# Moving the output product, the B products and some sums between the slots of a selective scan

**Profile.** One profiled execution on the slowest core, in us unless ns is written; L12 is line 12 of the kernel. 1 busy time (PEld: TensorE's weight loads), 2 busy tenths in 40 slices (PEclk: granted clock), 3 DMA queues, 4 the chain that ended last, 5 costly groups with the idle time before them and its releaser, 6 DMA issues. The chain is left out here.

```text
span 1106.7 us, 11503 instructions
## 1 busy us (share of the span) xinstructions
PE 1015.5 (92%) x3344; PEld 574.2 (52%) x3344; DVE 777.7 (70%) x988; ACT 734.1 (66%) x1424; POOL 661.8 (60%) x566
## 2 busy tenths in 40 slices
PE   8999999887899699799899997997889779999998
PEld 3447878632255255354453453553434434477786
DVE  4624444533799989899899899898987857244444
ACT  4468988759966656667558568565650044688886
POOL 0254444320789769778788698797788501544443
PEclk9899999986879789799798698896977789999999
DMA  6220203031112112112111121121112042202030
GB/s 196 77 76 1 87 1 96 13 100 44 39 58 76 40 39 77 53 44 76 40 58 58 39 76 59 39 76 55 42 68 72 33 153 77 76 2 86 1 96 10
DMA packets 28415, 66.66 MB, mean 60 GB/s; under 512 B 5344, under 2 KB 5600, under 8 KB 28096
## 3 DMA queue, kind: packets, MB, share of 16 engines
q1 hardware_dynamic: 28352, 65.92, 17.9%
HBM read 63.42 MB, written 2.49 MB: 60 GB/s over the span
## 5 line engine op out<-in xcount | busy, mean ns | idle before, releaser
L1304 DVE TENSOR_TENSOR_SCAN h<-decay,ps_m 128x1024 f32<-128x1024 f32 x128 | 292.6, 2286 | 6.5 <-issue 2.3
L831 PE MATMUL ps_m<-g,su 80*128 80x512 f32 x512 | 279.1, 672 | 19.0 <-DVE h L1304 12.0
L439 POOL TENSOR_TENSOR hidden_low_f<-hidden_f,hidden_high_f 128x512 fp32r<-128x512 f32 x96 | 124.5, 1297 | 164.6 <-ACT hidden_f L399 164.6
L1007 ACT ACTIVATE decay<-delta,aneg 128x256 f32<-128x256 f32 x512 | 211.9, 495 | 6.3 <-DVE delta L1216 5.5
L1137 POOL TENSOR_TENSOR hc_for_vector<-h,cb 128x1024 f32<-128x1024 f32 x80 | 193.0, 2412 | 18.7 <-DVE u L1225 13.7
L831 PEld LDWEIGHTS ps_m<-g,su 80*128 80x128 f32 x512 | 104.5, 214 | 144.4 <-issue 127.0
L537 DVE TENSOR_TENSOR hidden_low_f<-ps_f,hidden_high_f 128x512 fp32r<-128x512 f32 x96 | 66.4, 692 | 141.0 <-ACT ps_f L396 140.9
L1108 POOL TENSOR_TENSOR g<-kern,bt 64x512 f32<-64x512 f32 x128 | 139.2, 1088 | 16.0 <-ACT bt L974 13.2
L1018 ACT ACTIVATE su<-ps_m 64x256 f32<-64x256 f32 x64 | 24.0, 375 | 178.1 <-PE ps_m L824 101.9
L1137 POOL TENSOR_TENSOR hc_for_pe<-h,cb 128x1024 f32<-128x1024 f32 x48 | 119.2, 2483 | 5.5
L433 POOL TENSOR_TENSOR w_low_f<-w_f,w_high_f 128x512 fp32r<-128x512 f32 x32 | 39.5, 1292 | 102.0 <-DVE gates_f L502 102.0
(11 more groups left out here) (156 smaller groups left out, 1711.5 us busy)
## 6 DMA issues: line engine op xcount, KB each, us to landing
cb<-c_scratch SPq DMA_DIRECT2D x64, 512.0 KB, 3.6
gates_spread_f<-g_scratch SPq DMA_DIRECT2D x64, 256.0 KB, 4.8
w_f<-in_w SPq DMA_DIRECT2D x32, 256.0 KB, 6.3
x_res<-in_x SPq DMA_DIRECT2D x4, 256.0 KB, 3.6
x_scratch<-x_res SPq DMA_DIRECT2D x4, 256.0 KB, 4.8
decay<-in_conv_w SPq DMA_DIRECT2D x1, 1024.0 KB, 7.6
decay<-x_scratch SPq DMA_DIRECT2D x1, 1024.0 KB, 6.6
out_x<-a SPq DMA_DIRECT2D x4, 256.0 KB, 4.5
```

The source lines that it names most:

```text
L439: pool.tensor_tensor(hl[:, q % RING, :], hf[:, q % RING, :], hh[:, q % RING, :].bitcast(F32), ALU.subtract)\
L831: mm = pe.matmul(ps[:, 2 * et + b, :], su[c % 2][:, et * 128:(et + 1) * 128], g[c % 2][:, b * NS // 2:(b + 1) * NS // 2, :], start=True, s ...
L1007: act.activation(decay[:, half, et, :, n, :], delta[:, et, half * HL:(half + 1) * HL].rearrange("p (c t) -> p c t", t=CH), ACT.Exp, scale= ...
L1304: dve.tensor_tensor_scan(h[un % HR][:, :, :].rearrange("p n t -> p (n t)"), decay[:, half, et, ch, :, :].rearrange("p n t -> p (n t)"), ps ...
```

**Starting point.**

- time, median of 3 runs: 1114.53 us (1102.75 to 1117.04)
- profiled execution: 1108.45 us, span 1106.7 us
- granted TensorE clock, mean of the span: 0.893 of full
- busy: TensorE / VectorE / ScalarE / GpSimd: 92% / 70% / 66% / 60%
- VectorE's scans (L1304): 128 x 2286 ns = 292.6 us, from 279.8 to 877.2 us
- V products (L831): 512 matmuls, 279.1 us
- B products (L795): 256 matmuls, median 267 or 268 ns
- TensorE's sums (L844): 512 matmuls, 99.8 us

**Computes.**

```python
x = x + 0.5 * ffn(layernorm(x))                      # 8 experts, entmax gates
x = x + mamba(layernorm(x))                          # 2 layers of the following
x = x + 0.5 * ffn(layernorm(x))

def _block(x, ...):                                  # D_INNER 256, D_STATE 16
    xb, z = split(in_proj(x))
    xb = silu(causal_conv4(xb) + cb)
    delta, Bm, Cm = split(xb @ xp_w.T)               # 8, 16, 16
    delta = softplus(delta @ dtw.T + dtb)
    dA = exp(delta[..., None] * -exp(a_log))
    mi = delta[..., None] * Bm[:, :, None, :] * xb[..., None]
    # over time: v = 0.6 * v + mi_t ; h = dA_t * h + v ; y_t = h . C_t
    y = (ys + dp * xb) * silu(z)
    return y @ ow.T                                  # added to x
```

**Change tried.** In TensorE's stream the output product goes from slot 5 to 6, the B products from slot 7 to 9 and the second gate product from slot 9 to 10. ScalarE copies the B products in slot 9 instead of 7, and VectorE adds the residual in slot 7 instead of 6. TensorE's 32 sums of a pair are dealt out anew: 14 of them in the pair itself instead of 16, 18 in the first two slots of the next pair instead of 16. Sums 0 to 15 are those of the first tile, 256 columns wide, the others are 128 columns wide. Nothing is added or removed.

```diff
-                    summed = {9: (0, 4), 10: (4, 7), 11: (7, 12), 13: (12, 14), 15: (14, 16)}
-                    summed_late = {0: (16, 20), 1: (20, 32)}
+                    summed = {10: (0, 2), 11: (2, 8), 13: (8, 11), 15: (11, 14)}
+                    summed_late = {0: (14, 19), 1: (19, 32)}
...
-                            if i and k == 5:
+                            if i and k == 6:
                                 out_product(i - 1)
                             if more and k == 6:
                                 dt_product(n, 1)
-                            if more and k == 7:
-                                b_products(n)
                             if more and k == 8:
                                 gate_product(n, 0)
                             if more and k == 9:
+                                b_products(n)
+                            if more and k == 10:
                                 gate_product(n, 1)
...
-                            if more and k == 7:
+                            if more and k == 9:
                                 copy_b(n)
...
-                            if i and k == 6:
+                            if i and k == 7:
                                 residual(i - 1)
```

**Forecast.** VectorE and TensorE, each busy 69 of 75 us in a pair, were taken to leave only VectorE's standstill to win. About 26 us won less 7 us lost, net 19 to 20, gave 1094 us, range 1077 to 1109.

**After the run.** New time over old: 1.0117, so slower.

The kernel after takes 1122.83 us (median of 20 runs, 1113.73 to 1135.62), the kernel before 1111.64 us (20 runs, 1096.32 to 1123.40). The ratio is 1.0117, with a 95% interval of 1.0085 to 1.0149: the change makes the kernel slower by about 1%, some 11 us. Ratios here leave out executions that took over 1.5% more than the fastest of the same kernel, medians and ranges take in all of them. Single executions of one kernel lie up to 27 us apart; where that comes from is part of what follows.

The account below looks back on a forecast made before the run.

Parts of the forecast that it names:

- Both are one chain: Scan stage, slots 6 to 8: late residual delays B products, V product and VectorE's carry addition; 4.4 us in six pairs.
- The wait for the gated output: TensorE's wait before the output product: it goes too, but held up VectorE little; no size given.
- What can be won is the time in which VectorE stands still: Scan stage: VectorE is busy 69 of 75 us a pair; its V product waits are 4.5 us a pair at most.
- About 1 us a pair for TensorE's fuller slots: Moved B products, second gate product and sums cost about 1 us in each of seven pairs, 7 us.
- the net gain of 19 to 20 us: Whole kernel: about 26 us off VectorE's path, less 7 us for TensorE's moved work.
- The way to the other side: TensorE's fuller slots 10 to 15 and 0 to 1: VectorE loses 5 us a pair against 4.4 won, about 1119 us.

**Why the prediction was wrong.**

I had forecast 1094 us, faster than before; the kernel became slower (1122.83 against 1111.64 us, a ratio of 1.0117). A pair has 16 slots, one scan of VectorE each, and the V product of a slot is TensorE's product that its scan reads.

**Main cause.** The output product was moved behind the V product of slot 6, and the residual in front of VectorE's log1p factors (L1202) in slot 7. Together the two moves cost more than the wait that they took away. It shows best with one chance element removed: in slot 5 GpSimd's product of the states and a VectorE instruction start within 0.03 us of each other, and the loser is held up. With GpSimd's small copy of slot 4 moved one slot on, in both kernels, VectorE won this in every pair of the profiles, and then the schedule before takes 1102.44 us and the schedule after 1125.83. Putting the output product alone back into slot 5 brings that to 1097.12 us; putting the residual alone behind the factors brings it to 1099.87. Either one undoes the whole loss, so the loss needs both. The B products and the sums stood in their new places in both of these, so it isn't their move that makes this loss.

**How it works, step by step, with the chance element removed.** (1) TensorE used to do the output product while it waited for scan 4. Moved, it leaves a gap of 5.08 us (3.6 in the last of the six pairs), after which the V product of slot 6 takes 3.75 us, TensorE at 1.2 GHz, where it took 1.88 to 1.93 us at 2.4 GHz in four of six pairs. (2) The output product, 3.8 us, now stands in front of the V product of slot 7, and VectorE waits for that 2.7 us in three pairs and 5.2 in the other three. Slot 6 takes 7.6 to 10.6 us instead of 5.4 to 7.1. (3) In that time GpSimd finishes all it has, so its product of slot 7 starts with the end of the scan. (4) The residual holds the factors back by 0.6 us; they start 0.05 us behind GpSimd's product and take 2.85 us instead of 0.83. With the output product back they take 0.85 us though the residual is still in front, because GpSimd's product then starts 1.65 us later than they do. That both moves are needed is shown by putting them back one at a time; that it goes by these steps is read from the traces, and how much of it is the clock's wasn't isolated.

**"Both are one chain, and six pairs times 4.4 us, about 26 us, come off VectorE's path."** That TensorE would no longer wait for the residual was right: this wait is gone, and VectorE's wait for V products fell from 25.5 to 11.4 us in 410 us. The size was wrong. Slot 7 got shorter by 11.1 us in six pairs, not by 26, since the factors gave 12 us of it back (6 x 2.0) and the residual itself moved into the slot.

**"The wait for the gated output goes as well, but it held up VectorE little."** This is the step that failed. I looked at what the wait cost and put the move of the output product at nothing, and not at what it was good for in that place: it filled TensorE's gap, and it was out of the way of the V product of slot 7. Nor did the sum have a term for the residual in front of the factors. With the chance element removed, slot 6 became longer by 17.9 us in six pairs (35.9 against 53.8 us), which is more than slot 7 gave. In the two profiles of the kernels as they are it is 8.7 us, and most of that follows from slot 5: four of the six pairs after lost slot 5 and have slot 6 at 7.26 or 7.27 us without a wait for TensorE, the other two have it at 7.35 and 8.11 with waits of 2.73 and 3.19 us for the V product.

**"What can be won is the time in which VectorE stands still."** I took VectorE's durations as fixed. In the two profiles its idle time fell, and its busy time rose by 14.5 us between 280 and 880 us (540.90 to 555.43), and by 23.0 over the whole span, with the same instructions. The Trainium skill says, in "SBUF — State Buffer", under "Who interferes with whom", that a VectorE instruction with two SBUF inputs contends with a GpSimd instruction that reads SBUF. The traces agree: L1202 takes 0.68 us when it gets through first and 2.86 when GpSimd's product does, and the residual, one of whose inputs lies in PSUM, took 0.66 to 0.69 us in every place where the two profiles have it.

**"About 1 us a pair for TensorE's fuller slots."** In the kernel after the size looks right: slot 1 grew by 0.86 us a pair, slots 9 to 15 didn't grow, and dealing the sums out nearly as before gave 1126.22 us against 1122.83, so this term didn't decide the outcome. But there VectorE comes late to those slots. With the output product back in slot 5 and the chance element removed, slots 9 to 15 took 4.8 us a pair more than in the schedule before and slot 1 0.9, 5.7 together, and of 42.6 us won in slots 5 to 8 of six pairs only 8.7 were left. So this term was too small by a factor of over 5 where the rest of the gain came, and the net gain of 19 to 20 us didn't come there either: that kernel takes 1097.12 us against 1102.44 for the schedule before.

**The way to the other side** that I named was that fuller slots make every V product late by 5 us a pair, to 1119 us. The outcome lies on that side for another reason, a late V product of slot 7 and the factors held up. The 5 us a pair are there, though, in the kernel with the output product put back, where slots 6 to 8 gain more than that.

**The chance element.** In the two profiles VectorE lost slot 5 in four of the pairs after and in one before, and slot 5 is 6.3 us longer in the sum. How often it is lost in the other executions isn't known. That is not the loss that the change makes: with VectorE always first, the schedule before gained (1102.44 us, ratio 0.9947 to the kernel before beside it) and the schedule after didn't (1125.83 against 1122.83 us). A lost slot 5 makes a pair of the schedule before some 5 us longer (80.8 against 75.5), but in the schedule after a pair that wins it waits for the V product of slot 7 instead. The toss hid part of the loss. Why in the schedule after, with the toss removed, pairs of 78 and 82 us come in turns stays open; 2.5 us of their difference lie in slot 6, where the V products of slots 7 and 8 take 3.70 or 7.20 us by the clock, and most of the rest in slots 10 to 13. Also open is whether moving the B products alone would gain: it took 1118.02 us with runs from 1099.39 to 1121.76, and wasn't tried with the toss removed.

**What to carry to other kernels.**

A wait on an engine that others wait for may be the best place for the work that stands in it: before moving work out of it, look at which instruction of that engine the others wait for next, and whether the work now stands in front of that. When VectorE and GpSimd both read SBUF, treat the order in which they start after a common event as part of the schedule: put VectorE's instructions with two SBUF inputs right behind the event and those with a PSUM input after them. Where two starts lie within some 0.03 us, the times of single runs scatter and hide effects of a per cent; remove the tie first, in both kernels, and compare then. A wait that is taken away comes back elsewhere when the work is only moved: here VectorE's waits for V products were 44.8 us in the schedule before and 42.3 in the best one after, in other slots.

**What I hadn't expected of the hardware.**

A VectorE instruction of 0.68 us takes 2.8 to 2.9 us if GpSimd's product of 2.35 us gets through first, and GpSimd's product is drawn out to 2.91 us if VectorE does. By the recorded starts GpSimd was ahead each time: by 0.03 or 0.05 us it won in every pair of the profiles, by 0.02 us either won, in the kernel after within one execution, and by 0.01 us VectorE won, twice. A gap of 5.08 us or more on TensorE was followed by matmuls at half clock in all six pairs of the kernel after, 3.75 us for a V product. With a gap of 2.58 us and a half-clock output product behind it, the same V product took 1.88 us in four pairs of the kernel before and 2.94 and 3.62 in two others.
